# Edge stage of a graph kernel: groups of 11 tiles in three sets of buffers instead of groups of 8 in two sets, with the lane numbers in PSUM

## The edit

A group is now 11 tiles (1408 rows), worked on in three sets of 4, 4 and 3 tiles, each with its own buffers, PSUM tiles and semaphores. The setup stage rounds a block's edge count up to a multiple of 1408 rows, with at least two groups a block; the division by 11 is made by a multiplication and a shift, which adds four small VectorE instructions. sorted_edges grows from 148 x 8 to 124 x 11 tiles, and it is filled with blanks by 44 DMAs of 31 rows a partition, where it was 32 DMAs of 37. The 128 lane numbers that VectorE compares with are copied once to a PSUM tile and read from there. TensorE's order in a round is now three transposes, then the three weight products with the sums of the third set of the round before, of the first and of the second between and behind them. Besides, some semaphores of the phases that each phase made for itself (s_step, s_asked, s_rooted) are made once in program() and shared; the hunks that do only that are left out below.

```diff
@@ -43,16 +43,17 @@
 SG = 4
 G = T // SG
 SORT_A, SORT_B = 104, 148
-OCT = 8
-OCTS = T // OCT + 2 * NB
-EPA = OCTS * OCT * P
+SETS = ((0, 4), (4, 4), (8, 3))
+GRP = 11
+GRPS = -(-T // GRP) + 2 * NB + 2
+EPA = GRPS * GRP * P
 HID, NSH = 64, 16
 STEPS, ALPHA = 10, 0.1
 PAY = D + 2
 BANK = 512
 CHUNKS = [(c, min(BANK, NP - c)) for c in range(0, NP, BANK)]
 BIG = 1.0e30
-BLANK = 37
+BLANK = 31
 EPS = 1e-5
 WIN = 32
 NW = NP // WIN
@@ -184,11 +185,12 @@
         pp = ctx.enter_context(nc.psum_tensor("setu_pp", [P, 2, NB], F32))
 
         s_x, s_idx, s_vec, s_w, s_y = sem("s_x"), sem("s_idx"), sem("s_vec"), sem("s_w"), sem("s_y")
-        s_const, s_step, s_rows, s_pool = sem("s_const"), sem("s_step"), sem("s_rows"), sem("s_pool")
+        s_step, s_asked, s_rooted = m.s_step, m.s_asked, m.s_rooted
+        s_const, s_rows, s_pool = sem("s_const"), sem("s_rows"), sem("s_pool")
         s_turned, s_q, s_qread = sem("s_turned"), sem("s_q"), sem("s_qread")
         s_read = [sem(f"s_read{i}") for i in range(2)]
         s_cnt, s_pref, s_rng, s_red = sem("s_cnt"), sem("s_pref"), sem("s_rng"), sem("s_red")
-        s_asked, s_rooted, s_nq, s_sh = sem("s_asked"), sem("s_rooted"), sem("s_nq"), sem("s_sh")
+        s_nq, s_sh = sem("s_nq"), sem("s_sh")
         s_blk, s_less, s_sign = sem("s_blk"), sem("s_less"), sem("s_sign")
         s_srcp, s_blank, s_filled = sem("s_srcp"), sem("s_blank"), sem("s_filled")
         BATCH = 8
@@ -383,10 +385,14 @@
             dve.sem_inc(s_cnt, 1)
             dve.wait_ge(s_pref, 1)
             run(v.tensor_copy(tot[:, :], pp[:, 1, :]))
-            rows = OCT * P
+            rows = GRP * P
             run(v.tensor_scalar(tot[:, :], tot[:, :], float(rows - 1), float(2 * rows), ALU.add, ALU.max))
             run(v.tensor_copy(octs[:, :], tot[:, :]))
-            run(v.tensor_scalar(octs[:, :], octs[:, :], 10, None, ALU.logical_shift_right))
+            run(v.tensor_scalar(octs[:, :], octs[:, :], 7, None, ALU.logical_shift_right))
+            run(v.tensor_copy(octf[:, :], octs[:, :]))
+            run(v.tensor_scalar(octf[:, :], octf[:, :], float(2 ** 13 // GRP + 1), None, ALU.mult))
+            run(v.tensor_copy(octs[:, :], octf[:, :]))
+            run(v.tensor_scalar(octs[:, :], octs[:, :], 13, None, ALU.logical_shift_right))
             run(v.tensor_copy(octf[:, :], octs[:, :]))
             run(v.tensor_tensor_scan(end[:, :], octf[:, :], m.zero[:, 0:NB], 0.0, ALU.add, ALU.add))
             run(v.tensor_tensor(first[:, :], end[:, :], octf[:, :], ALU.subtract))
...
@@ -1255,25 +1261,26 @@
         def sem(name):
             return ctx.enter_context(nc.semaphore(f"edge_{name}"))
 
-        QS = range(2)
+        QS = range(len(SETS))
         lane = sb("lane", [P, P], F32)
         wd = sb("wd", [GT * D, GT, HID], F32)
-        pay = sb("pay", [P, 2, GT, PAY], I32)
-        attr = sb("attr", [P, 2, GT, D], F32)
-        idx = sb("idx", [P, 2, GT], I32)
-        half = sb("half", [P, 2, GT, HID], F32)
-        attrT = sb("attrT", [GT * D, 2, P], F32)
-        pre = sb("pre", [P, 2, GT, HID], F32)
-        hid = sb("hid", [P, 2, GT, HID], F32)
-        hot = sb("hot", [P, 2, GT, P], F32)
-        rel = sb("rel", [P, 2, GT], F32)
+        pay = sb("pay", [P, GRP, PAY], I32)
+        attr = sb("attr", [P, GRP, D], F32)
+        idx = sb("idx", [P, GRP], I32)
+        half = sb("half", [P, GRP, HID], F32)
+        attrT = sb("attrT", [GT * D, len(SETS), P], F32)
+        pre = sb("pre", [P, GRP, HID], F32)
+        hid = sb("hid", [P, GRP, HID], F32)
+        hot = sb("hot", [P, GRP, P], F32)
+        rel = sb("rel", [P, GRP], F32)
         base = sb("base", [P, 1], F32)
         inv = sb("inv", [P, NB], F32)
         ps_t = [ctx.enter_context(nc.psum_tensor(f"edge_ps_t{i}", [GT * D, P], F32)) for i in QS]
         ps_h = [ctx.enter_context(nc.psum_tensor(f"edge_ps_h{i}", [P, GT, HID], F32)) for i in QS]
         ps_s = ctx.enter_context(nc.psum_tensor("edge_ps_s", [P, HID], F32))
-
-        s_const, s_w, s_inv, s_step = sem("s_const"), sem("s_w"), sem("s_inv"), sem("s_step")
+        lanes = ctx.enter_context(nc.psum_tensor("edge_lanes", [P, P], F32))
+
+        s_const, s_w, s_inv, s_step = sem("s_const"), sem("s_w"), sem("s_inv"), m.s_step
         s_load, s_pay_free, s_attr, s_pay_dve, s_idx, s_half, s_t, s_attrT, s_h, s_pre, s_hid, s_seg = (
             [sem(f"{n}{i}") for i in QS] for n in (
                 "s_load", "s_pay_free", "s_attr", "s_pay_dve", "s_idx", "s_half", "s_t", "s_attrT", "s_h",
@@ -1281,10 +1288,14 @@
         s_full, s_read = sem("s_full"), sem("s_read")
         rows = a.sorted.rearrange("(t p) c -> p t c", p=P)
 
+        def part(buf, q):
+
+            return buf[:, SETS[q][0]:sum(SETS[q])]
+
         def bounds(eng, b):
 
-            return (eng.value_load(m.tab[0:1, bass.ds(b + SLO, 1)], min_val=0, max_val=OCTS - 2),
-                    eng.value_load(m.tab[0:1, bass.ds(b + SHI, 1)], min_val=2, max_val=OCTS))
+            return (eng.value_load(m.tab[0:1, bass.ds(b + SLO, 1)], min_val=0, max_val=GRPS - 2),
+                    eng.value_load(m.tab[0:1, bass.ds(b + SHI, 1)], min_val=2, max_val=GRPS))
 
         block = ctx.enter_context(nc.Block())
 
@@ -1292,14 +1303,14 @@
         def _(sp):
             def load(o, q):
                 take(sp, s_pay_free[q], 2)
-                sp.dma_start(pay[:, q], rows[:, bass.ds(o * OCT + q * GT, GT), :]).then_inc(s_load[q], 16)
+                sp.dma_start(part(pay, q), rows[:, bass.ds(o * GRP + SETS[q][0], SETS[q][1]), :]).then_inc(s_load[q], 16)
 
             sp.wait_ge(s_const, 2)
             for j in range(GT):
                 sp.dma_start(wd[j * D:(j + 1) * D, j, :], a.w1a[D:2 * D, :]).then_inc(s_w, 16)
             for q in QS:
                 sp.sem_inc(s_pay_free[q], 2)
-            last = sp.value_load(m.tab[0:1, SHI + NB - 1:SHI + NB], min_val=2 * NB, max_val=OCTS)
+            last = sp.value_load(m.tab[0:1, SHI + NB - 1:SHI + NB], min_val=2 * NB, max_val=GRPS)
             with sp.Fori(0, last) as o:
                 for q in QS:
                     load(o, q)
@@ -1311,13 +1322,13 @@
             pool.iota(lane[:, :], [[1, P]], base=0, channel_multiplier=0,
                       allow_small_or_imprecise_dtypes=True).then_inc(s_const, 1)
             pool.memset(wd[:, :, :], 0.0).then_inc(s_const, 1)
-            last = pool.value_load(m.tab[0:1, SHI + NB - 1:SHI + NB], min_val=2 * NB, max_val=OCTS)
+            last = pool.value_load(m.tab[0:1, SHI + NB - 1:SHI + NB], min_val=2 * NB, max_val=GRPS)
             with pool.Fori(0, last):
                 for q in QS:
                     take(pool, s_idx[q])
-                    for j in range(GT):
-                        pool.indirect_dma_start(half[:, q, j, :], None, a.half,
-                                                bass.IndirectOffsetOnAxis(idx[:, q, j:j + 1], 0)).then_inc(s_half[q], 16)
+                    for j in range(SETS[q][0], sum(SETS[q])):
+                        pool.indirect_dma_start(half[:, j, :], None, a.half,
+                                                bass.IndirectOffsetOnAxis(idx[:, j:j + 1], 0)).then_inc(s_half[q], 16)
 
         @block.vector
         def _(dve):
@@ -1333,25 +1344,31 @@
             dve.sem_inc(s_inv, 1)
             run(v.memset(base[:, :], 0.0))
             dve.wait_ge(s_const, 2)
+            run(v.tensor_copy(lanes[:, :], lane[:, :]))
             for q in QS:
                 dve.sem_inc(s_seg[q], 1)
-            got = dve.alloc_register("halves")
-            dve.reg_mov(got, 0)
+            got = [dve.alloc_register(f"halves{q}") for q in QS]
+            for q in QS:
+                dve.reg_mov(got[q], 0)
             with dve.Fori(0, NB) as b:
                 lo, hi = bounds(dve, b)
                 with dve.Fori(lo, hi):
-                    dve.reg_add(got, got, 16 * GT)
-                    count = dve.snap(got, min_val=16 * GT, max_val=16 * GT * OCTS)
+                    counts = []
                     for q in QS:
+                        k = SETS[q][1]
+                        dve.reg_add(got[q], got[q], 16 * k)
+                        counts.append(dve.snap(got[q], min_val=16 * k, max_val=16 * k * GRPS))
+                    for q in QS:
+                        k, count = SETS[q][1], counts[q]
                         take(dve, s_pay_dve[q])
-                        run(v.tensor_scalar(rel[:, q, :], pay[:, q, :, D + 1], base[:, 0:1], None, ALU.subtract))
+                        run(v.tensor_scalar(part(rel, q), part(pay, q)[:, :, D + 1], base[:, 0:1], None, ALU.subtract))
                         dve.sem_inc(s_pay_free[q], 1)
                         take(dve, s_seg[q])
-                        v.tensor_tensor(hot[:, q], lane[:, :].unsqueeze(1).to_broadcast([P, GT, P]),
-                                        rel[:, q, :].unsqueeze(2).to_broadcast([P, GT, P]), ALU.is_equal)
+                        v.tensor_tensor(part(hot, q), lanes[:, :].unsqueeze(1).to_broadcast([P, k, P]),
```

(41 more changed lines are left out.)

## What the kernel has to compute

```python
edge_index = jnp.stack([src, dst])
...
def _L3_gnn_ref(x, edge_index, edge_attr, u, batch, W1a, b1a, W1b, b1b, W2a, b2a, W2b, b2b):
    row, col = (edge_index[0], edge_index[1])
    n = x.shape[0]
    m = jnp.concatenate([x[col], edge_attr], axis=1)
    m = jax.nn.relu(m @ W1a + b1a) @ W1b + b1b
    summed = jax.ops.segment_sum(m, row, num_segments=n)
    counts = jax.ops.segment_sum(jnp.ones((m.shape[0],), m.dtype), row, num_segments=n)
    agg = summed / jnp.maximum(counts, 1.0)[:, None]
    h = jnp.concatenate([x, agg], axis=1)
    out = jax.nn.relu(h @ W2a + b2a) @ W2b + b2b
    return out
...
h = jnp.maximum(_layernorm(x, axis=-1), 0.0)
x = x + _L3_gnn_ref(h, edge_index, edge_attr_32, L3_gnn_u, batch0, ...)
```

## Baseline

| what | value |
|---|---|
| time, median of 3 (lowest to highest) | 4300.65 us (4278.25 to 4310.8) |
| the profiled execution's own time | 4310.5 us |
| its span | 4308.3 us |
| mean granted TensorE clock | 0.643 |
| busy PE, PEld, DVE, ACT, POOL | 2768.8, 1684.8, 1950.7, 821.9, 2431.0 us |
| first and last gather of the edge stage begin | 2999.4 and 4215.9 us |
| in the edge stage from 3100 to 4200 us, busy PE, PEld, DVE, ACT, POOL | 634.54, 493.29, 257.77, 196.88, 769.56 us |
| GB/s in the first four of 40 slices of the span | 277, 0, 31, 23 |

### Profiler output for the unedited kernel

One profiled execution on the slowest core, in us unless ns is written; L12 is line 12 of the kernel. 1 busy time (PEld: TensorE's weight loads), 2 busy tenths in 40 slices (PEclk: granted clock), 3 DMA queues, 4 the chain that ended last, 5 costly groups with the idle time before them and its releaser, 6 DMA issues. The chain is left out here.

```text
span 4308.3 us, 67204 instructions
## 1 busy us (share of the span) xinstructions
PE 2768.8 (64%) x14351; PEld 1684.8 (39%) x14402; DVE 1950.7 (45%) x4635; ACT 821.9 (19%) x2238; POOL 2431.0 (56%) x2675
## 2 busy tenths in 40 slices
PE   0067777788883666666666669996555556555557
PEld 0022222245551333333333346664444444444444
DVE  7889899955553444444444431122222222222220
ACT  2011111156551111111111100000111111111111
POOL 0056776766304777777774046701776767776661
PEclk5589899977785555555555579996555555555555
DMA  7010111000001222222221101000222221122331
GB/s 277 0 31 23 23 23 23 23 22 23 12 0 39 57 57 55 56 56 55 55 57 46 29 21 23 23 1 15 36 37 37 36 36 38 37 36 35 35 35 11
DMA packets 318719, 165.35 MB, mean 38 GB/s; under 512 B 207566, under 2 KB 300030, under 8 KB 318462
## 3 DMA queue, kind: packets, MB, share of 16 engines
q0 software_dynamic: 78336, 55.49, 8.0%
q1 hardware_dynamic: 182750, 75.05, 6.9%
q10 hardware_dynamic: 57600, 34.43, 3.1%
HBM read 108.37 MB, written 55.16 MB: 38 GB/s over the span
## 5 line engine op out<-in xcount | busy, mean ns | idle before, releaser
L1319 POOL DMA_INDIRECT edge_half<-half_rows,edge_idx x880 | 855.2, 972 | 368.5 <-issue 259.0
L904 POOL DMA_INDIRECT conv_ring<-features,hw x784 | 742.2, 947 | 248.7 <-issue 242.9
L535 PE MATMUL adja_ps<-adja_hot_key,adja_hot_low 128*128 128x512 bf16 (+1 forms) x1950 | 457.7, 359 | 297.7 <-PEq L76 261.5
L1398 PE MATMUL edge_ps_s<-edge_hid,edge_hot 128*128 128x64 f32 x1760 | 415.4, 418 | 274.7 <-PEq L76 274.7
L1398 PEld LDWEIGHTS edge_ps_s<-edge_hid,edge_hot 128*128 128x128 f32 x1760 | 406.1, 330 | 370.1 <-issue 354.7
L481 POOL DMA_INDIRECT sorted_edges<-adja_pay,adja_place x416 | 417.2, 1003 | 185.6 <-issue 99.6
L525 DVE TENSOR_SCALAR adja_hot_key<-room 128x800 bf16<-128x800 int16 x1000 | 496.2, 496 | 0.0
L1354 DVE TENSOR_TENSOR edge_pre<-edge_ps_h,edge_half 128x256 f32<-128x256 f32 x220 | 93.3, 424 | 775.3 <-DMA edge_half<-half_rows,edge_idx 661.0
L535 PEld LDWEIGHTS adja_ps<-adja_hot_key,adja_hot_low 128*128 128x128 bf16 x2000 | 171.4, 104 | 584.1 <-issue 532.1
L1139 PE MATMUL prop_ps<-adjT,wide 128*96 128x512 bf16 (+1 forms) x1750 | 352.5, 358 | 38.5 <-PEq L76 38.5
L921 DVE TENSOR_TENSOR room<-conv_hot,room 128x1792 f32<-128x1792 f32 x100 | 202.5, 2025 | 209.3 <-DVEq L76 208.1
(11 more groups left out here) (287 smaller groups left out, 3709.8 us busy)
## 6 DMA issues: line engine op xcount, KB each, us to landing
sorted_edges<-setu_blank SPq DMA_DIRECT2D x32, 629.0 KB, 13.3
edge_pay<-sorted_edges SPq DMA_DIRECT2D x222, 68.0 KB, 2.0
edge_half<-half_rows,edge_idx POOLq DMA_INDIRECT x880
conv_ring<-features,hw POOLq DMA_INDIRECT x784
source_rows<-conv_ring SPq DMA_DIRECT2D x112, 112.0 KB
room<-source_rows ACTq DMA_DIRECT2D x100, 112.0 KB
wide<-source_rows ACTq DMA_DIRECT2D x100, 112.0 KB
adja_pay<-pay_in SPq DMA_DIRECT2D x104, 68.0 KB
```

Of the source, the lines that this page charges most:

```text
L535: last = nc.tensor.matmul(ps[i][:, c:c + n], hot_low[:, j, :], hot_key[:, j, c:c + n], start=first, stop=True, skip_group_check=True)
L904: pool.indirect_dma_start(ring[:, q, j, :], None, a.h, bass.IndirectOffsetOnAxis(src[:, g * UN + j:g * UN + j + 1], 0)).then_inc(s_row[q], 16)
L1319: pool.indirect_dma_start(half[:, q, j, :], None, a.half, bass.IndirectOffsetOnAxis(idx[:, q, j:j + 1], 0)).then_inc(s_half[q], 16)
L1398: last = nc.tensor.matmul(ps_s[:, :], hot[:, q, j, :], hid[:, q, j, :], start=first and j == 0, stop=True, skip_group_check=True)
```

## Forecast, written ahead of the run

GpSimd's gathers were taken to set the edge stage's pace. 4300 - 76 (fewer gathers) - 95 (index waits) - 8 (lanes in PSUM) + 4 (fill and small instructions) = 4125 us, range 4092 to 4172.

## On the chip

Faster: a run takes 4.2% less time than it did.

The changed kernel took 4107.03 us (median of 4, 4089.43 to 4113.73) against 4296.47 us for the kernel before (median of 4, 4278.25 to 4310.8). The recorded ratio of the executions is 0.958 (the quotient of the two medians is 0.956), with a 95% interval from 0.9529 to 0.9631: faster. The profiled execution took 4113.28 us, its span is 4111.3 us.

What follows compares the result with a forecast made beforehand.

Steps and rivals of the forecast that it cites:

- Fewer gathers: Edge stage, GpSimd: 74 or 75 groups, 814 to 825 gathers instead of 880, each worth 972 + 294 ns: about 76 us less.
- Waits that go: Edge stage, after a block's end: most of 109.4 us of index waits goes, as 11 gathers in stock replace 8: 95 us.
- Lanes in PSUM: Edge stage: the one-hot comparison no longer disturbs gathers, mean falls from 972 towards 947 ns: at most 20 us, counted 8.
- The setup: First slice: the larger blank fill and four small instructions cost 2 to 5 us, counted as 4.
- The way to a slower kernel that the prediction named: Edge-stage rounds: three transposes first or slower PSUM comparison outlast gathers, over 16.5 us a round, about 4320 us; slower: 0.02.

## Afterwards

### Why the prediction was right

The prediction gave 4125 us for 4107 measured, inside its range of 4092 to 4172. The main cause of the outcome is that GpSimd, whose gathers set the pace of the edge stage, spends 198.7 us less there (busy plus idle 1223.7 us before, 1025.0 us after), and the whole kernel's profiled execution became 197.2 us shorter. Three things make the sum: 66 gathers fewer, gaps between gathers that are gone, and gathers that are no longer stretched. The first the prediction had in size and mechanism. The second it had in size, with a mechanism that holds for a part of it only, so that its 95 us for 93 measured are partly luck. The third it had as a mechanism and put too low.

- *Fewer gathers, predicted 76 us.* The prediction expected 74 or 75 groups of 11 tiles in place of 110 groups of 8. It was 74, so 66 gathers at 946 + 302 ns, 82 us. With groups of 12 tiles in sets of 4, 4 and 4, which gives 888 gathers, the stage took 89.8 us more than the changed kernel's, 1.21 us for each of the 74 gathers more: close to the 1.25 us that one gather's busy time and the gap before the next sum to.
- *Waits that go, predicted 95 us.* Idle time of GpSimd beyond the usual 0.30 us between gathers, summed over gaps of more than 0.4 us, fell from 100.4 to 7.1 us, 93 us. The prediction put all of it down to the end of a block, where two sets hold 8 gathers in stock and three hold 11. Three causes were found instead.
  - *The turn between two blocks, about 37 us.* What counts is not the stock but how many gathers the other sets hold. A set's addition comes about 2.4 us after its last gather began, its next index 0.7 us later, and meanwhile GpSimd works for the other sets: 4 gathers, 5.0 us, before; 7 or 8, 8.75 to 10 us, after. So an index typically lay ready for 3.3 us before its gather began, and for 7.0 us after the change. At a turn the first addition comes 6.2 us after its set's last gather has begun, 3.8 us late. The old margin does not cover that, since a gather begins at the earliest 1.0 us after its index is written: where no late blank rows add to it, a turn lost about 1.6 us. In the changed kernel the index still lay ready for 2.4 to 3.9 us at every turn, and no long gap is left there. The stock alone does not explain this: with groups of 8 in sets of 3, 3 and 2 (5 or 6 gathers in the other sets) the gaps were 64.7 us, against 103.3 us with groups of 8 in sets of 4 and 4, both with the lanes in PSUM. With blanks that name different nodes in both, the turn's loss fell from 1.6 us in sets of 4 and 4 to between 0.2 and 0.7 us in sets of 3, 3 and 2. The expectation of 80 to 110 us for that kernel, by the stock of eight alone, was wrong.
  - *Blank rows, about 44 us, which the prediction had not seen.* All of them named node 3199, so a blank tile gathers the same DRAM row 128 times, and the addition of the two blank sets at the end of a block came 4.2 to 7.1 us after the start of the set's last gather in place of 2.4. With blanks that name 37 nodes and nothing else changed, the kernel before lost only 56.0 us in gaps instead of 100.4, and took 4240.91 us against 4300.89. The change gathers 32 tiles more than the 782 that the edges fill, in place of 98, and it has the wider margin. The margin is enough without the other: with groups of 12, where 106 such tiles are gathered and the last set of a block is still 4.4 to 5.1 us late, all gaps sum to 6.2 us.
  - *Gaps at every 112th gather, about 13 us, also not seen.* They are no wait for an index, and they are gone in the changed kernel. Why is open.
- *Lanes in PSUM, counted as 8 us of at most 20.* VectorE compares the edges' source numbers with 128 lane numbers, which it now reads from PSUM, so that the comparison no longer stretches a gather that begins beside it. Gathers fell from 972 to 946 ns in the mean, 22.9 us over 880. With the lanes in PSUM alone the old kernel's mean was 944 ns and its stage 21.8 us shorter, so the upper bound of 20 was too low: it priced the fall to a median of 947 ns at some 814 gathers. In the changed kernel, going back to SBUF cost only 8.5 us, as fewer gathers are stretched at the new pace of comparisons against gathers even with the lanes in SBUF: 72 of 814 against 128 of 880.
- *The setup, counted as 4 us.* It cost about 1 us: the first weight load of the adjacency stage, which follows the setup, began 228.9 to 230.0 us after the span's start in the three kernels with the old groups and 230.1 to 231.0 us in the five with new ones. That the edge stage's first gather came 2.7 us later in the changed kernel (3002.1 against 2999.4) says little, as this start varies by 59 us between the kernels for other reasons.
- *The way to a slower kernel that the prediction named.* It said that three transposes ahead of the first product, or a slower comparison from PSUM, might outlast the gathers of a set. They did not: a round of 11 gathers takes 13.75 us at 1.25 us each, after the start only one gather of the stage waits noticeably (1.25 us), and the comparison from PSUM took 692 ns where the one from SBUF took 693.

By the terms of the sum, 76 + 95 + 8 - 4 = 175 us were predicted, and 82 + 93 + 23 - 1 = 197 us are measured in the profiled executions; the medians are 189 us apart. The mis-sized terms are the fewer gathers (6 us short) and above all the lanes (15 us short).

### What to carry to other kernels

Where one engine issues gathers without pause, count its instructions and price each at busy time plus the gap of issue; then check that what each set's turnaround takes (landing, use, next index) is covered by the gathers of the other sets, at the end of a block too. Padding that all points at one row was not free here: let it name different rows, or leave enough gathers in other sets to cover its late landing. And where a VectorE instruction with two SBUF operands runs beside the gathers, one operand in PSUM frees them, but only for as long as the two really overlap.

### What the runs showed of the hardware

A gather is stretched only if it begins while the comparison with two SBUF operands runs, and then by what is left of the comparison, less some 0.13 us. A comparison and the gather that begins under it, from the timeline of the kernel before:

```profile
3520.30 0.69 DVE L1350 TENSOR_TENSOR edge_hot<-edge_lane,edge_rel 128x512 f32<-128x512 f32 x1 [0.35 <-DVEq L76]
...
3520.59 1.21 POOL L1319 DMA_INDIRECT edge_half<-half_rows,edge_idx  x1 [0.30 <-issue]
```

0.40 us of the comparison were left, and the gather took 1.21 us, 0.26 more than the usual 0.95. Of the 880 gathers 153 began within a comparison, what these took beyond the median of 947 ns sums to 22.9 us, and all 128 gathers that the timeline gives 0.98 us or more are among them. After the change 133 of 814 begin within a comparison, and what they took beyond 947 ns sums to 0.1 us. With the operand alone changed in the old kernel, the longest gather fell from 1304 to 1002 ns. The Trainium skill says in "SBUF — State Buffer", section "SBUF: two separate sides", that VectorE with two SBUF inputs and GpSimd with an instruction that reads SBUF share one port pair, held for a whole instruction by the one that starts first. The trace agrees as far as the gather waits for the comparison's end: 0.26 us with two SBUF inputs, none with one in PSUM. It does not agree that the gather holds the ports for its whole instruction: in the kernel before, 156 of the 220 comparisons began while a gather was running, and all 220 took 691 to 694 ns.

Gathers that read one DRAM row for all 128 partitions land late: at the end of a block, 4.2 to 7.1 us from the start of a set's last gather to the addition, against 2.3 to 2.6 us with 37 rows named in turn (2.3 to 3.1 us with 30 in the smaller sets of 3, 3 and 2). What in the memory path causes it was not tried, nor whether another row than that of node 3199 would do the same.

One thing stays unexplained. In the kernel before with spread blanks, seven gathers that are exactly 112 apart, from the 114th to the 786th, begin 2.08 to 2.23 us after their predecessor has ended. Each is the second gather of its set, so its index was already in use, and the profile names no wait for any of them. The first of the seven takes the place of the gap at its turn. In the changed kernel the gathers of these numbers begin 0.30 to 0.31 us after their predecessor, as they do with groups of 12 and, with blanks spread, in sets of 3, 3 and 2; a single gap of 1.25 us, at another number, is left beside that of the start.
